# Where the eighth token tile's statistics stand in VectorE's prologue

## The diff under test

The statistics of tile 7 (`stats_a(GB + 3)`, the eighth tile) are issued directly behind those of tile 6, ahead of the copies of the table rows and of the low part of Wv. Before, they stood behind the low part of tile 5. Nothing else differs.

```diff
             copy_q(0, 1)
             norm_low(GB)
             stats_a(GB + 2)
+            stats_a(GB + 3)
             dve.wait_ge(st0_t, 1)
             for i in range(2):
                 nc.vector.tensor_copy(st_rows[:, i * D:(i + 1) * D], ps_t[i][0:NB, :]).then_inc(st_rows_made, 1)
             split_wa(2, 4)
             copy_q(0, 2)
             norm_low(GB + 1)
-            stats_a(GB + 3)
             split_wa(3, 5)
             copy_q(0, 3)
             norm_low(GB + 2)
```

## What the kernel has to compute

```python
def _sln(h, w, ln_g, ln_b, Wg, bg, Wb, bb):          # block 0, also used behind the attention
    mu = jnp.mean(h, axis=-1, keepdims=True)
    var = jnp.mean((h - mu) ** 2, axis=-1, keepdims=True)
    ln = (h - mu) / jnp.sqrt(var + EPS) * ln_g + ln_b
    return (w @ Wg.T + bg)[:, None, :] * ln + (w @ Wb.T + bb)[:, None, :]

h = _sln(hidden, w, ...)
q, k, v = split_heads(h @ Wqkv.T + bqkv)             # 16 heads
att = jax.nn.softmax(q @ k.T, axis=-1) / D ** 0.5
h1 = (att @ v) @ Wp.T + bp + hidden
x = _sln(h1, w, ...) + h1
...
# block 1: RMS norm with FiLM, single-head attention, projection, residual,
#          RMS norm with FiLM, exact GELU MLP (512 -> 2048 -> 512), residual
```

## Baseline

| | |
|---|---|
| median of 3 runs | 1537.26 us (1535.35 to 1537.46) |
| the profiled execution | 1538.34 us, span 1536.5 us |
| busy share of the span | TensorE 99%, VectorE 51%, ScalarE 38%, GpSimd 38% |
| mean granted clock of TensorE | 0.999 |
| GpSimd normalises tile 6 (L1794) | from 36.48 us, for 2.08 us |

### One profiled run, no edit

The page is one execution under the profiler, slowest core; times in us unless marked ns, Lnnn a source line. Parts: engine busy times, 40 slices in busy tenths (PEclk is TensorE's granted clock), DMA queues, the critical chain, the costliest instruction groups (busy, mean ns, idle before and its releaser), DMA issues.

```text
span 1536.5 us, 24573 instructions
## 1 busy us (share of the span) xinstructions
PE 1524.8 (99%) x9010; PEld 1238.6 (81%) x9010; DVE 790.7 (51%) x1620; ACT 590.3 (38%) x1883; POOL 579.5 (38%) x506
## 2 busy tenths in 40 slices
PE   8999999999999999999999999999999999999998
PEld 5788888888887668888788888888888888888887
DVE  6677777777766675555545342332524233252522
ACT  4556565656554446555554221211212121121210
POOL 6556666676654645443543311021211102121100
PEclk9999999999999999999999999999999999999999
DMA  7222222222126144333333220020201002020100
GB/s 249 66 82 85 83 91 79 95 76 90 62 77 233 69 138 158 97 103 123 125 121 120 69 69 15 1 82 0 75 7 68 14 1 81 0 75 7 55 1 28
DMA packets 60270, 117.88 MB, mean 77 GB/s; under 512 B 6384, under 2 KB 10480, under 8 KB 60176
## 3 DMA queue, kind: packets, MB, share of 16 engines
q1 hardware_dynamic: 59504, 116.55, 22.6%
q10 hardware_dynamic: 672, 0.10, 0.0%
HBM read 91.33 MB, written 25.30 MB: 76 GB/s over the span
## 4 chain that ended last, share of the span: by engine, by line
PE 98%; DVE 1%; POOL 1%; ACT 0%; issue 0%; POOLq 0%
PE bank L593 27%; PE bank L595 27%; PE bank L594 27%; PE bank L684 4%; PE bank L677 2%; PE bank L695 2%; PE bank L984 2%; PE bank L905 1%; PE bank L734 1%; PE bank L726 1%; PE bank L608 1%; PE bank L1008 1%; PE bank L601 1%; PE bank L927 1%; PE bank L987 0%; POOL xa L1794 0%
## 5 line engine op out<-in xcount | busy, mean ns | idle before, releaser
L1753 DVE CAST g_hi<-gf 128x512 fp32r<-128x512 f32 x128 | 68.5, 535 | 425.5 <-ACT gf L1293 425.5
L1293 ACT ACTIVATE gf<-bank,cols 128x512 f32<-128x512 f32 x128 | 88.2, 689 | 511.7 <-PE bank L595 511.7
L1124 ACT ACTIVATE pa<-bank,neg_max 128x128 f32<-128x128 f32 x512 | 181.3, 407 | 137.5 <-DVE neg_max L1411 137.5
L593 PE MATMUL bank<-w_hi,g_hi 128*128 128x512 f32 x512 | 200.5, 392 | 0.0
L593 PE MATMUL bank<-hb_hi,w_hi 128*128 128x512 f32 x512 | 199.3, 389 | 0.3 <-DVE vb_lo L1316 0.3
L595 PE MATMUL bank<-w_hi,g_lo 128*128 128x512 f32 x512 | 199.4, 389 | 0.0
L594 PE MATMUL bank<-w_lo,g_hi 128*128 128x512 f32 x512 | 199.2, 389 | 0.0
L595 PE MATMUL bank<-hb_hi,w_lo 128*128 128x512 f32 x512 | 199.2, 389 | 0.0
L594 PE MATMUL bank<-hb_lo,w_hi 128*128 128x512 f32 x512 | 199.2, 389 | 0.0
L1837 POOL TENSOR_TENSOR pa<-pa,rec 128x512 f32<-128x512 f32 x128 | 142.9, 1125 | 54.4 <-DVE rec L1434 54.1
L1811 POOL TENSOR_TENSOR xrc<-xrc,b 128x512 f32<-128x512 f32 x32 | 48.7, 1546 | 302.8 <-DMA xrc<-x_dram 302.6
(11 more groups left out here) (207 smaller groups left out, 3143.8 us busy)
## 6 DMA issues: line engine op xcount, KB each, us to landing
rows<-st_dram SPq DMA_DIRECT2D x32, 512.0 KB, 4.5
xb<-x_dram SPq DMA_DIRECT2D x60, 256.0 KB, 3.0
xa<-xt_in SPq DMA_DIRECT2D x32, 256.0 KB, 4.1
xra<-xt_in SPq DMA_DIRECT2D x32, 256.0 KB, 2.8
x_dram<-h SPq DMA_DIRECT2D x32, 256.0 KB, 2.0
xrb<-x_dram SPq DMA_DIRECT2D x32, 256.0 KB, 3.8
stage_w<-w_in SPq DMA_DIRECT2D x16, 512.0 KB, 3.8
x_dram<-xrb SPq DMA_DIRECT2D x32, 256.0 KB, 2.3
```

The costliest lines, as they stand in the source:

```text
L593: nc.tensor.matmul(dst, w_hi, a_hi, start=start, stop=False)
L1124: last = nc.scalar.activation(pa[:, j, m, :], scores_bank[j][:, m * P:(m + 1) * P], ACT.Exp, bias=neg_max[:, j * C + m:j * C + m + 1], acc ...
L1293: nc.scalar.activation(gf[f % 2][:], bank[f % 2][:], ACT.Gelu, bias=cols[:, B1_COL + f:B1_COL + f + 1])\
L1753: nc.vector.tensor_copy(g_hi[:, r, :], gf[f % 2][:]).then_inc(g_hi_ready, 1)
```

## Expected

TensorE, busy 99% of the span, was taken to bound the kernel. Stall 2.02 plus slow stretch 1.49, with about 0.1 us more, gave 3.6 us; 1537.26 - 3.6 + 0.3 is near 1534, taken as 1533.9 us, range 1532.2 to 1535.9.

## On the chip

Change in run time: -0.14%.

| | before | after |
|---|---|---|
| median of 22 runs each | 1535.93 us | 1533.97 us |
| range | 1534.65 to 1537.83 us | 1533.26 to 1535.82 us |
| mean of the same runs | 1536.29 us | 1534.11 us |
| ratio, 95% interval | | 0.9986, 0.998 to 0.9992 |
| the profiled execution | 1538.34 us | 1533.83 us |

The kernel is faster by 0.14%. The three runs known before the change had two of the high ones, so their median, 1537.26 us, stood 1.3 us above that of 22.

What follows compares the result with a forecast made beforehand.

Steps and rivals of the forecast that it cites:

- the slow pace: TensorE from the eighth tile's transposes to the third k-step behind: 3.31 us against 1.82 us one tile earlier, costing 1.49 us.
- the stall of 2.02 us: TensorE, after the third chunk of queries, waits 2.02 us for the eighth token tile from GpSimd; the wait should vanish.
- The favoured outcome: Whole kernel: faster by over 0.2%, chance 0.54.
- The root and the order: VectorE: late eighth-tile statistics cause the wait; about 1.1 us long, they fit 1.68 us idle before the table rows, delaying nothing.
- When the tile is ready: GpSimd, free from 38.56 us, delivers the eighth tile by about 45.6 us; TensorE asks at about 45.9 us.
- The crowding: VectorE's eighth low half, the values' copy and GpSimd's ninth tile crowd the first row maxima, giving back perhaps 0.3 us.
- The slower kernel of about 1541 us: First attention tile meets the crowding; TensorE waits long enough for a longer slow pace, about 1541 us; chance of slower 0.03.

## Looking back

### Why the prediction was right in its place and too large in its gain

**The cause.** The change wins time because TensorE no longer stands idle for about 2 us before the eighth tile's transposes. With the stall alone put back into the changed kernel (a wait of 2.50 us, nothing else altered) it took 1537.39 us, no less than the kernel before, which took 1536.15 us beside it; the changed kernel takes 1533.97 us. In that trace the stretch of TensorE from the seventh tile's transposes to the first product with the values took 21.54 us; less the wait that is 19.04 us, and with the change alone it is 19.36 - 0.31 = 19.05 us. In VectorE's old order, with the idle time filled by unused products, the stretch took 21.02 us, which less some 2.0 us of filled idle time is 19.0 us again. So VectorE's new order by itself gives TensorE nothing.

**What the idle time costs.** It has two parts. The first is its length, which no execution escapes: with the idle time of the kernel before filled by two unused products, so that the clock held, the same stretch took 21.02 us, against 19.36 us after the change: 1.66 us, which is the 2.02 us of before less the 0.31 us that is left, within 0.05 us. The second is the slow pace behind it: in both traces of the kernel before the granted clock fell from 1.00 (2.4 GHz) to 0.50 (1.2 GHz) for some 3 us, and the stretch took 22.72 and 22.67 us: 1.7 us more.

**The step that failed.** The prediction took the slow pace, 1.49 us by its rows, as part of every execution, and added it whole to the stall of 2.02 us. That term was mis-sized. The slow pace follows the idle time only sometimes: with the stall of 2.50 us in the changed kernel the trace shows a clock of 1.00 throughout behind it, and the kernel before has 9 of 22 runs at 1536.7 us or more and 13 at or below 1536.1. In every execution the two parts would put the means 22.72 - 19.36 = 3.36 us apart; they are 1536.29 - 1534.11 = 2.18 us apart. Less the 1.66 us that is always paid, that leaves 0.52 us, which an estimate from the 1.7 us turns into about three executions in ten. A second estimate comes out lower: filling the idle time with the two unused products took the mean from 1536.10 us (21 runs) to 1535.88 us (11 runs), 0.22 us, or about one execution in eight. With a standard deviation of about 1 us the runs can't tell these two apart. No execution of the kernel before without the slow pace was traced, so the share rests on the times and on the other kernels' traces. A profile shows one execution; this one showed a costly one.

The Trainium skill, in "TensorE: Matmul & The Clock Gate", Part 1, says that the monitor behind the clock runs free and does not start anew with the kernel, so that the moment of a change varies. The traces agree: the same idle time was followed by a fall while the transposes ran (they took 0.95 us), by a fall behind them (they took 0.63 us, and the clock stood at 0.50 from then on) and, somewhat lengthened, by none.

**The time and the gain.** The forecast was 1533.9 us, and 1533.97 us were measured, but two errors met there. The start, 1537.26 us, was a median of three runs with two high ones, 1.3 us above the median of 22; the gain, 3.4 us, was 1.4 us too large beside 1.96 us of medians. The favoured outcome, over 0.2% faster, did not come; 0.14% did.

**The root and the order.** That the eighth tile's statistics were late on VectorE, and that they fit into its 1.68 us of idle time in front of the table rows, held: the copies of the table rows follow them without delay.

**When the tile is ready.** The prediction bounded GpSimd's work by the large splits beside it and said that the tile would come 0.3 us before TensorE asks. It came 0.16 us after (GpSimd ended at 45.62 us, TensorE was free from 45.46), and the transposes started another 0.15 us later. The two operations ended 7.6 us behind the tile before, where the bound had allowed about 7.0: 2.75 us of power instead of 2.5, 4.81 us of normalisation instead of 4.4. This term was 0.6 us too small, and the stall shrank to 0.31 us instead of vanishing; behind that wait the clock stayed at 1.00.

**The crowding.** The low half, the copy of the values and GpSimd's ninth tile, closer together in front of the first attention tile, were to give back 0.3 us. They gave back nothing: the wait before the first product with the values is 0.60 us before and after, and no new wait for probabilities shows. When, in the changed kernel, VectorE's subtraction for Wp's low part was moved behind the fourth copy of queries, such a wait did appear (0.34 us), and that kernel took 1534.47 us. The slower kernel of about 1541 us, by a long wait there, did not come: no run of the changed kernel took over 1535.96 us.

**What GpSimd waits for.** Moving Wp's subtraction out of its way cut the normalisation from 4.81 to 2.61 us, while the power beside Wv's stayed at 2.76 us (0.56 us where no large subtraction runs). A large subtraction on VectorE thus holds GpSimd up. The 0.5 us by which 2.61 us exceeds the 2.08 us of the kernel before has no shown cause. The Trainium skill, in "Advanced Engine Details and Errata", GPSIMD Details, says that GpSimd shares a read and a write interface with VectorE and conflicts with its instructions that have two inputs in SBUF; these subtractions are of that kind, and the trace agrees.

### What to carry to other kernels

Price a stall of TensorE in two terms: its length, which every execution pays, and the slow pace behind it, which may come in only some of them (one to three in ten by the estimates here); a profile that shows the slow pace shows the dear case, so take the second term at a fraction and say which. When the runs of a kernel fall into two groups, three of them don't give its median to 1 us. To move a small operation of VectorE forward, look for idle time to put it in, but price the GpSimd work that it releases beside the large two-input operations it will then meet.

### What had not been expected of the hardware

- An idle time of 2.0 us of TensorE was followed by a granted clock of 0.50 in both traces that show it, once while the next transposes ran and once behind them; one of 2.50 us was followed by none. The full clock came back after about 3 us in both.
- GpSimd's normalisation of one tile, 2.08 us with no large subtraction beside it, took 4.81 us beside VectorE's copy, a small low part and one split (the large subtraction for a weight's low part) of 2.27 us, which is more than its own length and the split's together (4.35 us). Only GpSimd paid, although its normalisation had started 0.67 us before the split (40.81 and 41.48 us): the split took 2.27 us, as it did with GpSimd idle (2.28 us).
- The granted clock of a whole span (0.999 or 1.000) is a weak witness of a slow stretch of 3 us, because the idle end of the span counts too: 0.68 over the last 5 us in one trace, where no product was left to slow down.
- A product of the identity with full-precision operands, 128x512, took 0.88 us as two matmul instructions.
